# One block in four groups of row tiles between the masked attention's heads and the first router

### What is the reference?

```python
def _layernorm(x, eps=1e-5):                       # outer
    return (x - mean(x)) / sqrt(var(x) + eps)

x = x + _L0_xattn_ref(_layernorm(x), ...)          # ends in: out @ wo.T + bo
x = x + _L0_ffn_ref(_layernorm(x), ...)

def _L0_ffn_ref(hidden_states, ...):               # shape (4, 512, 256)
    ln1_out = _layernorm(hidden_states, ln1_weight, ln1_bias)
    qkv = einsum('sbh,oh->sbo', ln1_out, qkv_weight)
    # 16 query heads, 4 key and value heads of width 16, repeated 4 times
    scores = einsum('sbhd,tbhd->bhst', q, k) * scale
    probs = softmax(where(causal, scores, finfo.min))
    attn = einsum('bhst,tbhd->sbhd', probs, v).reshape(S, B, H)
    hidden_after_attn = hidden_states + einsum('sbh,oh->sbo', attn, proj_weight)
    ln2_out = _layernorm(hidden_after_attn, ln2_weight, ln2_bias)
    logits = einsum('th,eh->te', ln2_out.reshape(-1, H), router_weight)
    ...                                            # top 2 of 8 experts
    return hidden_after_attn + moe_out
```

### What does the change do?

The eight stages become one block, `grouped_layer`, which works by groups of four tiles in an order written out for each engine. The second normalisation takes its scale from the first one's variance v, as 1/sqrt(v + eps (v + eps)), and so reads x directly. GpSimd adds the bias, forms the first normalisation's result and adds the last residual. The transposed copy of that first result is left out. All weights of the block are loaded at its start. Some tiles share memory with others (`room`, `shared`, `wa`), and semaphores are cleared in batches of over 80 in place of over 100. The functions `scores` and `values`, not shown, hold the arithmetic of `small_attention` for one group.

```diff
--- before.py
+++ after.py
+        if len(self.USED) > 80:
 
...
-        qs = st.sb("qs", [P, R, GH, S], BF16)
+        if room is None:
+            qs = st.sb("qs", [P, R, GH, S], BF16)
+        else:
+            qs = room.bitcast(BF16).rearrange("p (r h s) -> p r h s", r=R, h=GH)
...
+def grouped_layer(nc, name, aT, x, xn, xnT, res, a, logits, xd, s_xd, ident, early, late):
...
+    T1, ATT, T2 = range(3)
+    TURNS = [(T1, 0), (T1, 1), (T1, 2), (T1, 3), (ATT, 0), (ATT, 1), (T2, 0), (ATT, 2), (ATT, 3), (T2, 1), (T2, 2), (T2, 3)]
...
+        pp = [st.ps(f"pp{i}", [P, 2, D]) for i in range(3)]
+        tp = [st.ps(f"tp{i}", [P, S]) for i in range(2)]
+        pq = [st.ps(f"pq{i}", [P, W]) for i in range(2)]
+        rt = st.ps("rt", [P, NT, E])
...
+        @block.sync
+        def _(sp):
...
+            sp.dma_start(wr[:, :, :], cols(a["L0_router"])).then_inc(s_w, 16)
+            for dst, src, done in early:
+                sp.dma_start(dst, src).then_inc(done, 16)
+            sp.wait_ge(s_pp, 2 * B)
+            for dst, src, done in late[:4]:
+                sp.dma_start(dst, src).then_inc(done, 16)
+            for g in range(B):
+                sp.wait_ge(s_n2, QT * (g + 1))
+                sp.dma_start(rows(xd[g * S:(g + 1) * S, :]), quad(xn, g)).then_inc(s_xd, 16)
+            sp.wait_ge(s_xa, B)
+            for dst, src, done in late[4:]:
+                sp.dma_start(dst, src).then_inc(done, 16)

+        @block.gpsimd
+        def _(pool):
+            pool.wait_ge(s_wo, 32)
+            for g in range(B):
+                nc.gpsimd.tensor_tensor(quad(x, g), quad(x, g), bo[:, :].unsqueeze(1).to_broadcast([P, QT, D]), ALU.add
+                                        ).then_inc(s_bo, 1)
+            for g in range(B):
+                pool.wait_ge(s_rs, g + 1)
+                for t in range(QT):
+                    m = g * QT + t
+                    nc.gpsimd.tensor_scalar(res[:, m, :], x[:, m, :], mv[:, 0, m, 0:1], rstd[:, g, 0, t:t + 1],
+                                            ALU.subtract, ALU.mult).then_inc(s_res, 1)
+            for g in range(B):
+                pool.wait_ge(s_add, 2 * (B + g + 1))
+                nc.gpsimd.tensor_tensor(quad(x, g), quad(x, g), quad(res, g), ALU.add).then_inc(s_xa, 1)
 
         @block.tensor
...
+            pe.wait_ge(s_wo, 32)
+            heads_out(0)
+            heads_out(1)
+            pe.wait_ge(s_w, 16 * 11)
+            for g in range(B):
+                turn(T1, g)
+                heads_in(g)
+                if g + 2 < B:
+                    heads_out(g + 2)
+            for g in range(B):
+                turn(ATT, g)
+                project(g)
+                if g == 1:
+                    turn(T2, 0)
+                    router(0)
+            for g in range(1, B):
+                turn(T2, g)
+                router(g)
...
+            root(0)
+            root(1)
+            act.wait_ge(s_w, 16 * 11)
+            for g in range(B):
+                evict(T1, g)
+                keep_heads(g)
+                if g + 2 < B:
+                    root(g + 2)
+            exps(0)
+            exps(1)
+            evict(ATT, 0)
+            exps(2)
+            evict(ATT, 1)
+            root2(0)
+            exps(3)
+            evict(T2, 0)
+            evict(ATT, 2)
+            root2(1)
+            evict(ATT, 3)
+            evict(T2, 1)
+            root2(2)
+            evict(T2, 2)
+            root2(3)
+            evict(T2, 3)
...
+            def enter(g):
+                dve.wait_ge(s_bo, g + 1)
+                for i in range(2):
+                    k = 2 * g + i
+                    dve.wait_ge(s_pp, k + 1)
+                    v = x[:, 2 * k:2 * k + 2, :]
+                    nc.vector.tensor_tensor(v, v, pp[k % 3][:, :, :], ALU.add).then_inc(s_add, 1)
+                dve.wait_ge(s_add, 2 * (g + 1))
+                spread(x, 0, g)
+                var = mv[:, 0, g * QT:(g + 1) * QT, 1]
+                own.after(nc.vector.tensor_scalar(ve[:, g, 0, :], var, EPS, None, ALU.add))
+                nc.vector.scalar_tensor_tensor(ve[:, g, 1, :], ve[:, g, 0, :], EPS, var, ALU.mult, ALU.add).then_inc(s_var, 1)
+
+            def normalize(g):
+                dve.wait_ge(s_std, g + 1)
+                nc.vector.reciprocal(rstd[:, g, :, :], rstd[:, g, :, :]).then_inc(s_rs, 1)
+                dve.wait_ge(s_rs, g + 1)
+                for t in range(QT):
+                    m = g * QT + t
+                    nc.vector.tensor_scalar(xn[:, m, :], x[:, m, :], mv[:, 0, m, 0:1], rstd[:, g, 1, t:t + 1],
+                                            ALU.subtract, ALU.mult).then_inc(s_n1, 1)
...
+            def residual(g):
+                dve.wait_ge(s_res, QT * (g + 1))
+                for i in range(2):
+                    k = 2 * (B + g) + i
+                    dve.wait_ge(s_pp, k + 1)
+                    v = res[:, g * QT + 2 * i:g * QT + 2 * i + 2, :]
+                    nc.vector.tensor_tensor(v, v, pp[k % 3][:, :, :], ALU.add).then_inc(s_add, 1)

+            def spread2(g):
+                r = slice(g * QT, (g + 1) * QT)
+                dve.wait_ge(s_add, 2 * (B + g + 1))
+                spread(res, 1, g)
+                nc.vector.tensor_scalar(ve2[:, r], mv[:, 1, r, 1], EPS, None, ALU.add).then_inc(s_var2, 1)
+
+            def normalize2(g):
+                r = slice(g * QT, (g + 1) * QT)
+                dve.wait_ge(s_std2, g + 1)
+                own.after(nc.vector.reciprocal(rstd2[:, r], rstd2[:, r]))
+                for m in range(g * QT, (g + 1) * QT):
+                    nc.vector.tensor_scalar(xn[:, m, :], res[:, m, :], mv[:, 1, m, 0:1], rstd2[:, m:m + 1],
+                                            ALU.subtract, ALU.mult).then_inc(s_n2, 1)

+            enter(0)
+            enter(1)
+            normalize(0)
+            enter(2)
+            normalize(1)
+            enter(3)
+            normalize(2)
+            normalize(3)
+            scores(0)
+            scores(1)
+            values(0)
+            scores(2)
+            residual(0)
+            values(1)
+            spread2(0)
+            scores(3)
+            normalize2(0)
+            residual(1)
+            values(2)
+            spread2(1)
+            values(3)
+            normalize2(1)
+            residual(2)
+            spread2(2)
+            residual(3)
+            normalize2(2)
+            spread2(3)
+            normalize2(3)
+            dve.wait_ge(s_rt, B)
+            nc.vector.tensor_copy(logits[:, :, :], rt[:, :, :])
...
-        qT = st.sb("qT", [P, 2, S])
-        kT = st.sb("kT", [P, 2, S])
-        v = st.sb("v", [P, 2, QT, P])
-        wmT = st.sb("wmT", [P, 2, S])
+        qT, kT, wmT = (room[:, k * 2 * S:(k + 1) * 2 * S].rearrange("p (i s) -> p i s", i=2) for k in range(3))
+        v = room[:, 6 * S:8 * S].rearrange("p (i t n) -> p i t n", i=2, t=QT)
+        probT = room[:, 8 * S:16 * S].rearrange("p (h t s) -> p h t s", h=2, t=QT)
...
-                attend16(nc, name + "at", scratch, consts, outT, s_selected, masks)
-                output16(nc, name + "wo", outT, w["wo"], w["bo"], x)
+                attend16(nc, name + "at", scratch, consts, outT, s_selected, masks, shared[:, NT * D:] if masked else None)
+                if not masked:
+                    output16(nc, name + "wo", outT, w["wo"], w["bo"], x)
...
+            shared = st.sb("shared", [P, 8 * 4 * D])
+            wa = st.sb("wa", [P, 8, DC, 2 * D])
+            negs = wa[:, :, :, :].rearrange("p e c f -> p (e c f)").bitcast(BF16).rearrange("p (k t s) -> p k t s", k=2, t=NT)
+            outT0 = shared[:, 0:NT * D].rearrange("p (a s) -> p a s", s=S)
+            res = shared[:, NT * D:].rearrange("p (t d) -> p t d", t=NT)
+            wd = shared[:, :].rearrange("p (e f d) -> p e f d", e=8, f=4)
+            E, K, N = 8, 2, 2 * NT + 8
+            logits, wk = st.sb("logits", [P, NT, E]), st.sb("wk", [P, NT, K])
+            xattn16("L0", {k: a["L0_" + k] for k in ("wq", "wk", "wv", "bq", "bk", "bv", "wo", "bo")}, outT0, True)
+            loads = expert_weights(wa, wd, [a["L0_w1"]], a["L0_w2"])
+            loads = [(dst, src, s_we) for dst, src in loads]
+            grouped_layer(nc, "L0g", outT0, x, xn, xnT, res, a, logits, xd, s_xd, ident, loads[:8], loads[8:])
...
-            layernorm(nc, "L0f0", x, res, xnT, ident)
-            layernorm(nc, "L0f1", res, xn, xnT, ident, (a["L0_ln1w"], a["L0_ln1b"]))
-            small_attention(nc, "L0f2", xnT, a["L0_wqkv"], xn)
-            transpose_rows(nc, "L0f3", xn, xnT, ident)
...
-                project_rows(nc, "L0f4", xnT, a["L0_proj"], residual, [(dst, src, s_we) for dst, src in loads[:8]])
-                layernorm(nc, "L0f5", res, xn, xnT, ident, (a["L0_ln2w"], a["L0_ln2b"]))
-                E, K, N = 8, 2, 2 * NT + 8
-                logits, wk = st1.sb("logits", [P, NT, E]), st1.sb("wk", [P, NT, K])
```

(160 more changed lines are left out.)

65 lines of the change are left out of this document (43 added, 22 removed).

### What does the profiler show before the change?

How to read it: one execution, slowest core, us unless ns; L and a number is a source line. 1 busy time by engine, 2 the same in 40 slices (tenths; PEclk the granted TensorE clock), 3 DMA queues, 4 the chain that set the end, 5 groups by cost and what they waited for, 6 DMA issues and landing times. The chain is left out here.

```text
span 2884.7 us, 35154 instructions
## 1 busy us (share of the span) xinstructions
PE 2409.5 (84%) x11232; PEld 1517.3 (53%) x11232; DVE 1532.1 (53%) x4478; ACT 948.1 (33%) x2169; POOL 594.0 (21%) x732
## 2 busy tenths in 40 slices
PE   6799984259959999999759995958956999599999
PEld 4334443246635556565536662645743333388888
DVE  5277755745555555555431116443564886555555
ACT  3246642013335544545311113211223677100100
POOL 3012110014442222222112223006253121000000
PEclk9989997659979999999869997978978899799999
DMA  6542200131130000000042231005335321000001
GB/s 219 183 96 68 70 6 6 62 127 59 54 130 1 1 1 1 1 1 1 1 126 88 93 121 60 8 22 121 115 108 179 100 76 42 22 15 19 15 19 37
DMA packets 156541, 178.52 MB, mean 62 GB/s; under 512 B 19252, under 2 KB 134337, under 8 KB 156221
## 3 DMA queue, kind: packets, MB, share of 16 engines
q1 hardware_dynamic: 135416, 129.75, 14.6%
q0 software_dynamic: 14176, 40.08, 4.5%
q10 hardware_dynamic: 6768, 6.45, 0.7%
HBM read 131.08 MB, written 45.14 MB: 61 GB/s over the span
## 5 line engine op out<-in xcount | busy, mean ns | idle before, releaser
L2098 POOL TENSOR_SCALAR L1a_prob<-L1a_prob,L1a_rec 128x128 f32<-128x128 f32 (+3 forms) x128 | 143.2, 1119 | 408.9 <-DVE L1a_rec L2017 400.0
L543 DVE CUSTOM_DVE_ANT_0 L0at_junk<-L0at_sq,L_neg_q 128x512 bf16<-128x512 f32 x256 | 167.8, 689 | 80.1 <-PE L0at_sq L440 80.1
L1997 DVE CUSTOM_DVE_ANT_0 L1a_prob<-L1a_sq,L1x_am 128x128 f32<-128x128 f32 (+3 forms) x256 | 112.7, 488 | 152.7 <-PE L1a_sq L1885 152.7
L539 DVE TENSOR_REDUCE L3at_rowmax<-L3at_sq 128x1 f32<-128x512 f32 x256 | 161.3, 685 | 52.6 <-PE L3at_sq L440 51.8
L2112 ACT ACTIVATE L1a_prob<-L1a_prob,L1a_neg 128x128 f32<-128x128 f32 (+3 forms) x256 | 140.1, 550 | 87.8 <-DVE L1a_en L2007 87.8
L2637 PE MATMUL L3fm_pp<-L3f_w,norm 128*128 128x256 f32 x768 | 168.5, 380 | 0.0
L2637 PE MATMUL L3fm_pp<-L3f_w,L3fm_hT 128*128 128x256 f32 x768 | 168.3, 383 | 0.0
L590 ACT ACTIVATE L0at_prob<-L0at_sk 128x512 f32<-128x512 f32 x256 | 139.2, 599 | 65.2 <-PE L0at_sk L467 63.5
L2637 PEld LDWEIGHTS L3fm_pp<-L3f_w,L3fm_hT 128*128 128x128 f32 x768 | 147.9, 193 | 20.7 <-issue 0.7
L2637 PEld LDWEIGHTS L3fm_pp<-L3f_w,norm 128*128 128x128 f32 x768 | 145.8, 191 | 19.1
L590 ACT ACTIVATE L3at_prob<-L3at_sk 128x512 f32<-128x512 f32 x256 | 134.6, 603 | 43.6 <-PE L3at_sk L464 42.9
(11 more groups left out here) (568 smaller groups left out, 4817.0 us busy)
## 6 DMA issues: line engine op xcount, KB each, us to landing
L1f_wa<-in_L_w SPq DMA_DIRECT2D x8, 1024.0 KB, 9.7
L1f_wd<-in_L_w SPq DMA_DIRECT2D x8, 1024.0 KB, 6.0
L0at_qs<-q_parts SPq DMA_DIRECT2D x96, 64.0 KB, 2.4
L0at_ks<-k_parts SPq DMA_DIRECT2D x96, 64.0 KB, 2.3
L3at_qs<-q_parts SPq DMA_DIRECT2D x96, 64.0 KB, 2.2
L3at_ks<-k_parts SPq DMA_DIRECT2D x96, 64.0 KB, 2.3
L3f_w<-in_L_W SPq DMA_DIRECT2D x24, 256.0 KB, 2.7
v_padded<-L0pj_vt POOLq DMA_DIRECT2D x16, 256.0 KB, 3.4
```

The costliest lines, as they stand in the source:

```text
L539: ins = nc.vector.tensor_reduce(dst, sq[k % NS][:, :], AX.X, ALU.max)
L543: ins = nc.vector.tensor_tensor_reduce(junk[:, k % 2, :], sq[k % NS][:, :], masks["neg_q"][:, (n // NG) * QT + t, :], 1.0, 3.0 * BIG, ALU. ...
L1997: nc.vector.tensor_tensor_reduce(prob[:, n % 2, h, tri_at(t)], sq[h][:, AT[t]:AT[t] + (t + 1) * P], am[:, n // NP, tri_at(t)], 1.0, 3.0 * BIG,
L2098: ins = nc.gpsimd.tensor_scalar(u, u, rec[:, 1, t:t + 1], None, ALU.mult)
```

### How fast was the old version?

| what | value |
|---|---|
| median of three executions | 2886.2 us |
| the profiled execution, its own time | 2886.51 us |
| span of the profiled execution | 2884.7 us |
| TensorE busy (matmul) | 2409.5 us, 84% |
| VectorE busy | 1532.1 us, 53% |
| ScalarE busy | 948.1 us, 33% |
| GpSimd busy | 594.0 us, 21% |
| mean granted TensorE clock | 0.908 |

### What happened to the run time?

Change in run time: -1.2%.

The changed kernel takes 2850.56 us (median of four executions, 2847.26 to 2854.8), against 2886.53 us before (median of four, 2884.45 to 2887.54): a ratio of 0.9877, 95% interval 0.986 to 0.9894, a gain of 36 us.

What follows compares the result with a forecast made beforehand. No engine bounds the 198 us stretch; stages pass rows back and forth. About 55 us ahead, 55 us attention, 27 us behind and 5 us added make 142 us, a gain of about 56 us: 2830 us, range 2814 to 2848 us.

Steps and rivals of the forecast that it cites:

- 55 us in place of 82 us: Ahead of the small attention: the stretch's first part was expected to shrink from 82 us to about 55 us.
- the three waits for a normalised group: Ahead of the scores: TensorE waits three times while VectorE adds, takes statistics and normalises one group, 5 us each.
- half of the heads: Ahead of the scores: TensorE does half of the heads' 22.7 us before VectorE is free for the scores.
- VectorE's idle 31 us: Ahead of the scores: the 31 us in which VectorE stood idle for the heads were to leave the path.
- I add 5 us for VectorE slowed by GpSimd and for exponentials that come late: Allowance over the stretch of 5 us for GpSimd slowing VectorE and for late exponentials.
- the attention (55): The small attention holds VectorE for 55 us, and its arithmetic was to stay.
- residual, statistics and normalisation (17: Behind the attention's start: three VectorE passes of 17 us, much of them between the attention's groups.
- the tail (10): At the stretch's end: 10 us for the last group's transposes and router.
- The rival: Twelve turns of transposes each wait 5.5 us; 66 us outweigh the gain, giving 2896 us; chance of slower 0.03.

### Why was the prediction wrong?

**The main cause of the gain.** The kernel became 36 us faster because the stretch between the masked attention and the first router shrank from 197.75 to 162.95 us. Three parts add up to that within half a us. Taking the second normalisation's scale from the first one's variance saves VectorE a pass of statistics and a square root's wait, and takes the writing of the first result out of the series between VectorE and TensorE: putting these back alone lengthened the stretch by 13.9 us. The interleaving of the groups is worth 12.1 us: with every step finished for all groups before the next, the stretch took 175.0 us. With both undone it took 188.6 us, so the last 9.2 us belong to the rest of the change. By the times of the whole kernel the first part is 11.3 us and the second 12.2 us.

**The direction and the place were right.** The forecast was a faster kernel by shortening this stretch; it came so, but with 34.8 us where 56 us were forecast, and the measured time lies outside the range.

**Ahead of the scores: the heads were mis-sized.** The forecast put 55 us in place of 82 us, though its terms add up to 52.7 us; 59.1 us were measured. TensorE's wait for weights (4.6 us), the output projection (16.9 us) and the three waits for a normalised group (5.2, 4.8 and 4.8 us) came as forecast. But half of the heads, put at 11.4 us from their 22.7 us before, took 14.5 us. These two pieces had a granted clock of 0.70 and 0.79, against 0.92 in the kernel before, where the heads of all groups ran in one piece. With the groups no longer interleaved all the heads took 20.9 us at a clock of 1.00; in the changed kernel they took 28.0 us. The claim that VectorE's idle 31 us would go is true of that one wait only; VectorE still stood idle for 37.7 us here, against 45.3 us before, now for output projections that TensorE's order puts behind the heads of an earlier group. No run changed TensorE's order.

**The step that failed: "I add 5 us for VectorE slowed by GpSimd and for exponentials that come late".** The two things named cost about 14 us. The exponentials alone made VectorE wait for 9.6 us, because ScalarE's order has them behind the fourth group's heads; moved ahead of these, the wait fell to 1.3 us and the stretch to 157.5 us. Beside GpSimd's sums, VectorE's products and normalisations behind the first score took some 4 us more than with GpSimd's passes on VectorE. Nor had the forecast a term for the last group's projection and square root, for which VectorE waited 4.8 us more. From the first score to the ranking 87 us were forecast and 103.8 us measured. VectorE was busy for 77.6 us of them, against 72 us forecast for the attention (55) and for residual, statistics and normalisation (17, which took 20.2 us). It was idle for 26.2 us, against the 15 us of the tail (10) and of the added 5. The tail was as forecast, with 8.2 us to the last router and 1.3 us to start the ranking.

**The move to GpSimd gained nothing.** The forecast counted the bias pass among what left the path, and sent the sum of x to GpSimd. With all three of GpSimd's passes back on VectorE the kernel took 2846.9 us, the same within the scatter. Two of them fit where VectorE is idle, and GpSimd had slowed VectorE by some 6 us in all. The bias pass had not been on the path before either: it ran beside TensorE's first matmuls of the output projection, and VectorE, which adds the products behind it, then waited for TensorE tile by tile, 0.44 us each from 422.74 us on. TensorE's projection took 16.7 us there and 16.9 us in the changed kernel. In the kernel before:

```profile
415.41 16.73 PE L680 MATMUL L0wo_pp<-L0wo_w,L_outT 128*128 128x256 f32 x64 [4.62 <-DMA L0wo_bb<-in_L_bo]
...
415.39 5.46 DVE L688 TENSOR_TENSOR x<-x,L0wo_bb 128x256 f32<-128x256 f32 x16 [5.36 <-DMA L0wo_bb<-in_L_bo]
420.75 1.55 DVE L692 TENSOR_TENSOR x<-x,L0wo_pp 128x256 f32<-128x256 f32 x4
422.74 0.42 DVE L692 TENSOR_TENSOR x<-x,L0wo_pp 128x256 f32<-128x256 f32 x1 [0.44 <-PE L0wo_pp L680]
```

**The rival did not come.** Waits of 5.5 us at each of twelve turns (a turn is one group's transposes) would have made the kernel slower. TensorE did stand idle ahead of eight of the turns, for 4.1 to 8.7 us, 43.3 us in all. Three of those waits, 14.8 us, lie on the path ahead of the scores, and the forecast had counted them; those behind the first scores lie beside VectorE's work in the attention.

**The range was too narrow** at its slow end: each wait between engines was given a mean cost or none, though the order of each engine's program was in the diff and the late exponentials could be read from it.

### What carries over to other kernels?

When stages are merged and interleaved, read each engine's written order against what each step needs: a step placed behind work that it does not depend on, as the exponentials here, makes the next engine wait (9.6 us; moved up, they gave the stretch back 5.5 us). Work that sits in series between two engines is worth its full length when it is removed: here 13.9 us with the groups interleaved and 13.6 us without, beside 12.1 and 11.4 us of VectorE's busy time, though in the changed kernel VectorE was idle for 37.7 of the 59.1 us ahead of the scores. Work moved off an engine that is idle around it gained nothing here, and cost some us where the two engines held each other up. And small groups have a price of their own: cut into four pieces with waits between them, the heads' matmuls took 28.0 us in place of 20.9 us.

### What did the runs show of the hardware?

GpSimd's sum over four tiles holds up VectorE's small product of two tiles in SBUF, the on-chip memory both read from, until it ends. In the changed kernel GpSimd's sum runs from 498.00 to 500.34 us; VectorE's product starts at 498.74 and ends at 500.49 us.

```profile
498.00 2.34 POOL L774 TENSOR_TENSOR x<-x,L1x_shared 128x1024 f32<-128x1024 f32 x1 [22.86 <-DVE L1x_shared L1000]
498.74 1.75 DVE L978 TENSOR_TENSOR L0g_sc<-L0g_sc,L0g_mx 128x128 f32<-128x128 f32 x1
```

The product took 1.75 us, and the next group's 1.74 us beside the next sum; with the sums on VectorE the four products of that line took 1.3 us together. The Trainium skill, in "SBUF — State Buffer", section "SBUF: two separate sides", describes the ports that GpSimd shares with VectorE as "an exclusive lock, not a bandwidth split", held for a whole instruction, against VectorE's operations with two SBUF inputs among others; the trace agrees here, with 1.75 us that end 0.15 us behind GpSimd's sum. It does not agree everywhere: beside GpSimd's forming of the first result (463.54 to 475.14 us, some 1.25 us for a tile), eleven of twelve of VectorE's products of two inputs in SBUF kept their 0.41 us, as without GpSimd, and one took 0.57 us. The Trainium skill, in "Perfetto Trace Analysis", section "Optimizing Scalar/DVE Operations", warns that moving work between VectorE and GpSimd "might not help"; the run without GpSimd agrees, at 2846.9 against 2850.6 us.

The same sums cost GpSimd about twice what they cost VectorE: 2.34 us in the row above for four tiles, against 1.22 us with the sums on VectorE.

TensorE's granted clock was lower in three of the four pieces into which the interleaving cuts the heads. Their 64 matmuls took 20.9 us in one piece, at 1.00 (2.4 GHz) throughout, and 28.0 us in four, at 0.70, 0.79, 0.66 and 1.00. The first piece came behind 5.16 us of idleness, eight transposes and a wait of 0.87 us, and its first 2.7 us ran at 0.50 (1.2 GHz); the fourth came behind a wait of 1.10 us.
